# Fused attention and expert layers: first loads reordered over two queues, gate of the first batch moved, products of ones added

### What does this kernel compute?

```python
# x: 4 batches x 512 tokens x 256 features, float32
x = layernorm(x + gla(x))        # gated linear attention, 4 heads
x = layernorm(x + moe(x))        # 8 experts, top 2, and a shared one
x = layernorm(x + ssd(x))        # state space layer
x = layernorm(x + mlp(x))        # gated MLP, 1024 hidden
# gla:
q, k = x @ Wq, x @ Wk
gk = log_sigmoid(x @ Wgk1 @ Wgk2 + bgk2) / 16
o = recurrence(q, k, x @ Wv, gk)          # decay exp(cumsum(gk))
g = x @ Wg
out = (o / rms(o) * g_norm_weight * silu(g)) @ Wo
```

### Which lines change?

The gate constants, the bias and the norm weight are issued from ScalarE's queue, and SyncE begins with the activations of batch 0. TensorE's first wait is for the two gate matrices alone. The value and gate weights are split apart from the output weight. The activations of batch 1 are issued behind the first piece of the expert weights, the tokens behind all four pieces, and the wait for the tokens stands at the first addition that reads them. ScalarE does the gate of batch 0 (absolute value, exponential, logarithm) ahead of its loop. TensorE multiplies ones by ones (128x128 float32, into PSUM bank 7, which nobody reads there) 1, 12, 6, 6 and 6 times at five of its early waits.

```diff
--- before.py
+++ after.py
@@ -190,12 +190,13 @@
             return hf_v.at(u, j - 1 if u >= LAST_UNITS and (u > LAST_UNITS or j > 0) else j)
         DN = ps[:, 7, :].rearrange("p (t d) -> p t d", t=UT)
 
-        in_qk, in_w, in_const, in_tokens = (ctx.semaphore("gla_" + n) for n in ("in_qk", "in_w", "in_const", "in_tokens"))
+        in_gate, in_qk, in_w, in_const, in_tokens = (
+            ctx.semaphore("gla_" + n) for n in ("in_gate", "in_qk", "in_w", "in_const", "in_tokens"))
         absorbed, absorbed_pool = ctx.semaphore("gla_absorbed"), ctx.semaphore("gla_absorbed_pool")
         consts, wgk_ps, w_scaled, w_hi, w_lo = (
             ctx.semaphore("gla_" + n) for n in ("consts", "wgk_ps", "w_scaled", "w_hi", "w_lo"))
         in_x = sig("in_x", 16)
-        QK_PARTS, W_PARTS, C_PARTS = 2, 3, 5
+        GATE_PARTS, QK_PARTS, W_PARTS, C_PARTS = 2, 2, 2, 4
 
         z_ps, q_ps, k_ps, v_ps = sig("z_ps", 1), sig("q_ps", 1), sig("k_ps", 1), sig("v_ps", 4)
         a_ps, kt_ps, o_ps, s_ps = sig("a_ps", 4), sig("kt_ps", 3), sig("o_ps", 4), sig("s_ps", 3)
@@ -240,13 +241,6 @@
 
         @block.sync
         def _(sp):
-            sp.dma_start(wgk1T, dram["Wgk1T"]).then_inc(in_const, 16)
-            sp.dma_start(wgk2, dram["Wgk2"]).then_inc(in_const, 16)
-            sp.dma_start(bgk[:, :], dram["bgk2"].rearrange("(p o) -> p o", o=1)).then_inc(in_const, 16)
-            for k in range(2):
-                sp.dma_start(gnorm[k * DV:(k + 1) * DV, :],
-                             dram["gnorm"].rearrange("(p o) -> p o", o=1)).then_inc(in_const, 16)
-
             def load_x(b):
                 sp.dma_start(xT[:, :, :], dram["xT"][:, b * SEQ:(b + 1) * SEQ].rearrange("(c p) t -> p c t", p=P))\
                   .then_inc(in_x.sem, 16)
@@ -270,13 +264,18 @@
             for i, n in enumerate(("Wv", "Wg")):
                 sp.dma_start(vgw[:, :, i, :], dram[n].rearrange("(c p) n -> p c n", p=P)).then_inc(in_w, 16)
             sp.dma_start(stage[:, W_O:W_ALL].rearrange("p (c n) -> p c n", c=V // P),
-                         dram["Wo"].rearrange("(c p) n -> p c n", p=P)).then_inc(in_w, 16)
+                         dram["Wo"].rearrange("(c p) n -> p c n", p=P)).then_inc(in_const, 16)
             sp.dma_start(factors[:, :], dram["norm_w"]).then_inc(in_later, 16)
             sp.dma_start(router[:, :, :], dram["router"].rearrange("(c p) e -> p c e", p=P)).then_inc(in_router, 16)
-            sp.dma_start(x[:, :, :], dram["x"].rearrange("(t p) d -> p t d", p=P)).then_inc(in_tokens, 16)
             for q in range(PIECES):
                 sp.dma_start(w_moe[2][:, q * PIECE:(q + 1) * PIECE], dram["w_moe"][:, q * PIECE:(q + 1) * PIECE])\
                   .then_inc(in_moe[q], 16)
+                if q == 0:
+                    sp.wait_ge(x_lo.sem, x_lo.at(0, 1))
+                    load_x(1)
+            sp.dma_start(x[:, :, :], dram["x"].rearrange("(t p) d -> p t d", p=P)).then_inc(in_tokens, 16)
+            sp.wait_ge(x_lo.sem, x_lo.at(1, 1))
+            load_x(2)
             sp.dma_start(small["cw"][:, :, :], dram["conv_w"].rearrange("(j p) k -> p j k", p=P))\
               .then_inc(arrived["in_small"], 16)
             sp.dma_start(small["cb"][:, :], dram["conv_b"].rearrange("(j p) -> p j", p=P), allow_slow_non_contiguous=True)\
@@ -287,9 +286,8 @@
             for n, source in (("a_log", "A_log"), ("dt_bias", "dt_bias")):
                 sp.dma_start(small[n][:, :], dram[source].rearrange("(o h) -> o h", o=1).to_broadcast([P, dram[source].shape[0]]))\
                   .then_inc(arrived["in_small"], 16)
-            for b in range(1, BATCH):
-                sp.wait_ge(x_lo.sem, x_lo.at(b - 1, 1))
-                load_x(b)
+            sp.wait_ge(x_lo.sem, x_lo.at(2, 1))
+            load_x(3)
             for b in range(BATCH):
                 for half in range(2):
                     unit_weights(2 * b + half)
@@ -437,13 +435,21 @@
             prime(act, x_hi, gate_act, e_ready, e_step, khi_act, kdec_act, qd_act, vg_sb, gs_sb, kt_sb, sq_sb, ot_hi, x_out,
                   mx_hi, lg_act, ratio_act, wt_act, hs_act, h_hi, y_act)
 
+            act.dma_start(wgk1T, dram["Wgk1T"]).then_inc(in_gate, 16)
+            act.dma_start(wgk2, dram["Wgk2"]).then_inc(in_gate, 16)
+            act.dma_start(bgk[:, :], dram["bgk2"].rearrange("(p o) -> p o", o=1)).then_inc(in_const, 16)
+            for k in range(2):
+                act.dma_start(gnorm[k * DV:(k + 1) * DV, :],
+                              dram["gnorm"].rearrange("(p o) -> p o", o=1)).then_inc(in_const, 16)
             act.wait_ge(in_x.sem, in_x.at(0, 16))
             act.activation(xs[0], xT[:, :, :], ACT.Copy).then_inc(x_hi.sem, 1)
             act.wait_ge(w_scaled, 1)
             act.wait_ge(in_qk, 16 * QK_PARTS)
             act.activation(w[0][:, 0:W_VG], stage[:, 0:W_VG], ACT.Copy).then_inc(w_hi, 1)
+            act.wait_ge(in_w, 16 * W_PARTS)
+            act.activation(w[0][:, W_VG:W_O], stage[:, W_VG:W_O], ACT.Copy).then_inc(w_hi, 1)
             act.wait_ge(w_scaled, 2)
-            act.activation(w[0][:, W_VG:], stage[:, W_VG:], ACT.Copy).then_inc(w_hi, 1)
+            act.activation(w[0][:, W_O:], stage[:, W_O:], ACT.Copy).then_inc(w_hi, 1)
 
             def experts_hi(b, q):
                 if b != 0:
@@ -634,6 +640,14 @@
                     last = act.activation(x[:, u * UT + t, :], acc[:, t, :], ACT.Identity, bias=mnb[:, t:t + 1],
                                           scale=mrs[:, t:t + 1])
                 last.then_inc(y_act.sem, 1)
+
+            gate_abs(0)
+            gate_exp(0)
+            gate_log(0)
+
+            def later(b):
+
+                return b if b > 0 else BATCH
 
             for p in range(FIRST, LAST):
                 decayed_queries(p, 3)
@@ -675,8 +689,8 @@
                 unit_ratio(p, 0)
                 hidden_hi(p - 1, 1, 8)
                 later_hi(p - 1, 2)
-                gate_abs(p + 2)
-                gate_exp(p + 2)
+                gate_abs(later(p + 2))
+                gate_exp(later(p + 2))
                 keys_to_tokens(p + 1, 0)
                 gate(p, 0, 0)
                 unit_weights(p, 0)
@@ -689,7 +703,7 @@
                 hidden_hi(p, 0, 1)
                 decayed_queries(p + 1, 1)
                 gate(p, 0, 2)
-                gate_log(p + 2)
+                gate_log(later(p + 2))
                 gate(p, 0, 3)
                 experts_hi(p + 1, 1)
                 normalized(p, 2)
@@ -736,19 +750,20 @@
             dve.tensor_tensor(xs[1], xT[:, :, :], xs[0].bitcast(F32), ALU.subtract).then_inc(x_lo.sem, 1)
             dve.wait_ge(w_hi, 1)
             dve.tensor_tensor(w[1][:, 0:W_VG], stage[:, 0:W_VG], w[0][:, 0:W_VG].bitcast(F32), ALU.subtract).then_inc(w_lo, 1)
-            dve.wait_ge(in_w, 16 * W_PARTS)
+            dve.wait_ge(w_hi, 2)
+            dve.tensor_tensor(w[1][:, W_VG:W_O], stage[:, W_VG:W_O], w[0][:, W_VG:W_O].bitcast(F32),
+                              ALU.subtract).then_inc(w_lo, 1)
             dve.wait_ge(in_const, 16 * C_PARTS)
 
             dve.tensor_scalar(stage[:, W_O:W_ALL], stage[:, W_O:W_ALL], gnorm[:, 0:1], None,
                               ALU.mult).then_inc(w_scaled, 1)
-            dve.wait_ge(w_hi, 2)
-            dve.tensor_tensor(w[1][:, W_VG:], stage[:, W_VG:], w[0][:, W_VG:].bitcast(F32), ALU.subtract).then_inc(w_lo, 1)
+            dve.wait_ge(w_hi, 3)
+            dve.tensor_tensor(w[1][:, W_O:], stage[:, W_O:], w[0][:, W_O:].bitcast(F32), ALU.subtract).then_inc(w_lo, 1)
             dve.wait_ge(in_router, 16)
             dve.tensor_copy(r2[:, :, 0:EXPERTS], router[:, :, :]).then_inc(r2_ready, 1)
             dve.wait_ge(r2_ready, 1)
             dve.tensor_tensor(r2[:, :, EXPERTS:], router[:, :, :], r2[:, :, 0:EXPERTS].bitcast(F32),
                               ALU.subtract).then_inc(r2_ready, 1)
-            dve.wait_ge(in_tokens, 16)
             dve.wait_ge(consts, 13)
 
             def later_lo(b, n):
@@ -882,6 +897,8 @@
             def residual(b, t):
                 if not runs(b):
                     return
+                if b == 0 and t == 0:
+                    dve.wait_ge(in_tokens, 16)
                 dve.wait_ge(y_ps.sem, y_ps.at(b, t + 1))
                 dve.wait_ge(x_out.sem, x_out.at(b, t - 1))
                 dve.tensor_tensor(res[:, t % 2, :], Y, x[:, b * TILES + t, :], ALU.add).then_inc(res_v.sem, 1)
@@ -1082,10 +1099,18 @@
         def _(pe):
             prime(pe, z_ps, q_ps, k_ps, v_ps, a_ps, kt_ps, o_ps, s_ps, t_ps, y_ps, mx_ps, lg_ps, wt_ps, gu_ps, dn_ps)
 
-            pe.wait_ge(in_const, 16 * C_PARTS)
+            def stay_awake(n):
+
+                for _ in range(n):
+                    pe.matmul(ps[:, 7, 0:P], ones[:, :], ones[:, :], start=True, stop=True)
+
+            pe.wait_ge(consts, 5)
+            stay_awake(1)
+            pe.wait_ge(in_gate, 16 * GATE_PARTS)
             for c in range(DC):
```

(6 more changed lines are left out.)

### What does the profiler show before the change?

One profiled execution on the slowest core, in us unless ns is written; L12 is line 12 of the kernel. 1 busy time (PEld: TensorE's weight loads), 2 busy tenths in 40 slices (PEclk: granted clock), 3 DMA queues, 4 the chain that ended last, 5 costly groups with the idle time before them and its releaser, 6 DMA issues.

```text
span 704.0 us, 13170 instructions
## 1 busy us (share of the span) xinstructions
PE 622.1 (88%) x4344; PEld 555.3 (79%) x4344; DVE 488.7 (69%) x1074; ACT 445.9 (63%) x841; POOL 338.7 (48%) x387
## 2 busy tenths in 40 slices
PE   3686799999999999989277999999999999999994
PEld 2465688998898989989145778989988899889993
DVE  2468877778777766746374997788788787666752
ACT  3587565566646454556476878767886679767442
POOL 1375853556345634424475866544544355733210
PEclk9989999999999999999698999999999999999998
DMA  7600201010101010134000000000000000000000
GB/s 247 219 32 0 80 13 61 2 60 2 43 21 62 1 61 2 62 143 202 1 1 0 1 1 2 1 1 2 13 19 2 1 1 16 17 1 1 32 2 30
DMA packets 12739, 25.62 MB, mean 36 GB/s; under 512 B 4257, under 2 KB 9729, under 8 KB 11393
## 3 DMA queue, kind: packets, MB, share of 16 engines
q1 hardware_dynamic: 12672, 24.78, 9.9%
HBM read 22.62 MB, written 2.16 MB: 35 GB/s over the span
## 4 chain that ended last, share of the span: by engine, by line
PE 37%; DVE 7%; issue 3%; ACT 3%; DMA 0%; POOL 0%; ACTq 0%; DVEq 0%; POOLq 0%
PE ssd_ps L73 7%; PE ssd_ps L75 7%; PE ssd_ps L74 7%; PE ssd_ps L2365 6%; PE ssd_ps L2290 3%; DVE ssd_cv L1918 3%; PE ssd_ps L2278 1%; PE ssd_ps L2301 1%; PE ssd_ps L2309 1%; PE ssd_ps L2269 1%; DVE ssd_m L1940 1%; PE ssd_ps L2270 1%; PE ssd_ps L2235 1%; PE ssd_ps L2185 1%; PE ssd_ps L2333 1%
## 5 line engine op out<-in xcount | busy, mean ns | idle before, releaser
L73 PE MATMUL gla_ps<-x_hi,w_moe_hi 128*128 128x256 f32 x320 | 93.9, 294 | 1.0 <-issue 0.5
L75 PE MATMUL gla_ps<-x_hi,w_moe_lo 128*128 128x256 f32 x320 | 90.0, 281 | 0.0
L74 PE MATMUL gla_ps<-x_lo,w_moe_hi 128*128 128x256 f32 x320 | 89.8, 281 | 0.0
L385 POOL TENSOR_TENSOR moe_hf<-moe_hf,moe_spread 128x256 f32<-128x256 f32 x64 | 49.3, 772 | 80.8 <-DVE moe_hf L954 68.4
L73 PE MATMUL ssd_ps<-mlp_x_hi,w_mlp_hi 128*128 128x256 f32 x256 | 75.5, 295 | 5.3 <-issue 5.3
L75 PE MATMUL ssd_ps<-mlp_x_hi,w_mlp_lo 128*128 128x256 f32 x256 | 71.3, 278 | 0.0
L74 PE MATMUL ssd_ps<-mlp_x_lo,w_mlp_hi 128*128 128x256 f32 x256 | 71.2, 278 | 0.0
L615 ACT ACTIVATE moe_hs<-gla_ps 128x256 f32<-128x256 f32 x80 | 30.7, 384 | 63.5 <-PE gla_ps L75 63.4
L73 PEld LDWEIGHTS gla_ps<-x_hi,w_moe_hi 128*128 128x128 f32 x320 | 60.7, 190 | 4.7 <-DVE x_lo L905 1.8
L954 DVE TENSOR_TENSOR moe_hf<-gla_ps,moe_hs 128x256 f32<-128x256 f32 x80 | 33.9, 424 | 44.0 <-ACT moe_hs L615 40.3
L74 PEld LDWEIGHTS gla_ps<-x_lo,w_moe_hi 128*128 128x128 f32 x320 | 60.8, 190 | 0.2
(11 more groups left out here) (295 smaller groups left out, 2162.0 us busy)
## 6 DMA issues: line engine op xcount, KB each, us to landing
moe_spread<-kept SPq DMA_DIRECT2D x8, 1024.0 KB, 4.7
w_moe_raw<-in_w_moe SPq DMA_DIRECT2D x4, 960.0 KB, 12.6
w_mlp_raw<-in_w_mlp SPq DMA_DIRECT2D x1, 3072.0 KB, 12.7
gla_xT<-in_xT SPq DMA_DIRECT2D x4, 512.0 KB, 4.0
x_tokens<-in_x SPq DMA_DIRECT2D x1, 2048.0 KB, 10.5
out_x<-mlp_acc SPq DMA_DIRECT2D x8, 256.0 KB, 2.1
w_ssd_raw<-in_w_ssd SPq DMA_DIRECT2D x1, 1288.0 KB, 6.1
w_ssd_out_raw<-in_w_ssd_out SPq DMA_DIRECT2D x1, 512.0 KB, 6.9
```

The lines of the kernel that those rows point to most:

```text
L73: pe.matmul(out, a[0], b[0], start=start, stop=False)
L74: pe.matmul(out, a[0], b[1], start=False, stop=False)
L75: return pe.matmul(out, a[1], b[0], start=False, stop=stop)
L385: pool.tensor_tensor(hf[:, j % 2, :], hf[:, j % 2, :], spread[:, j - SHARED, :], ALU.mult).then_inc(hw_p.sem, 1)
```

### How long did it take before?

| | before |
|---|---|
| median of 3 runs | 707.2 us (706.49 to 708.22) |
| profiled execution: time, span | 705.77 us, 704.0 us |
| mean granted TensorE clock | 0.972 of full speed |
| busy TensorE | 622.1 us (88%) |
| busy VectorE, ScalarE, GpSimd | 488.7, 445.9, 338.7 us |

### What did the forecast say?

No engine is full in the first 40 us; later TensorE is the bound (172.36 us busy in 180 us). Terms 2.8 + 2.5 + 4.2 - 1 = 8.5 us gain gave 698.5 us, range 694.5 to 703.5 us.

### What happened to the run time?

Faster: a run takes 0.52% less time than it did.

The changed kernel took 704.43 us (median of 8 runs, 700.66 to 705.82) against 707.71 us (8 runs, 706.49 to 709.06) for the kernel before: a ratio of 0.9948 with a 95% interval of 0.9926 to 0.9971. It is faster by 3.3 us. The forecast was 698.5 us, with a range of 694.5 to 703.5 us.

What follows compares the result with a forecast made beforehand.

Steps and rivals of the forecast that it cites:

- The front starts 2.8 us earlier: Pipeline fill, batch 0: with SyncE beginning with its activations, they are split near 5.2 us, 2.8 us earlier; gate product follows.
- The ones cost about 1 us: TensorE's early waits: products of ones lie largely in the wait for split weights, may run past it by 1 us.
- Tokens' wait and early logarithm bring 2.5 us: Chain gate, decays, queries, keys: VectorE's token wait and the logarithm's wait behind the first value copy go; 2.5 us gain.
- The wait for batch 1 brings 4.2 us: ScalarE, until 35.16 us: activations of batch 1, issued some 20 us earlier, arrive in time; its 4.24 us wait goes.
- The shift reaches the end whole: After the fill, TensorE is the bound, so whatever the fill gives up shifts all that follows and reaches the end whole.

### Why was the prediction right in direction and wrong in size?

The direction was right and the size was not: 8.5 us forecast, 3.3 us measured (707.71 to 704.43 us). The main cause of the measured gain is that batch 1 enters the pipeline earlier: ScalarE no longer waits for its activations and splits them at 30.85 us, against 35.16 and 34.55 us in two executions of the kernel before, and 3.3 to 3.6 us of this stand at 250 us; with like executions side by side, 3.6 us reach the end. The early issue of the load is not the only way to this: with it put back batch 1 is split at 33.16 us, still 1.4 to 2.0 us earlier, and the kernel is as fast (704.73 us). The main cause of the missing 5 us is that the reordered front, booked at 4.3 us, moved nothing at the scaled queries of batch 0, which start at 27.05 and 27.38 us before and at 27.00 and 26.99 us after the change. Half rate below is products that start 0.43 us apart (granted clock 0.5, 1.2 GHz), full rate 0.23 us (clock 1.0, 2.4 GHz). Each number of a variant comes from one traced execution, if it is not called the time of the kernel.

- **The front starts 2.8 us earlier: wrong.** The prediction moved the activations of batch 0 and took the gate product to follow. The activations were split 1.7 us earlier (6.22 against 7.94 us), but the next step needs the gate weight too, and the two small gate matrices, issued from ScalarE's queue at 2.2 to 3.1 us behind the first large loads, took 3.7 and 4.6 us to land (1.6 us each before). TensorE started the gate weight at 7.27 us instead of 5.08, and the weights were split at 8.99 us instead of 8.90. With the matrices issued first from SyncE's queue they took 1.7 and 1.6 us, the queries started 2.1 us earlier (24.91 us), and the kernel took 701.08 us. The Trainium skill, page "DMA: Bandwidth & Descriptors", section "Issuing engines are not separate DMA queues", says that transfers run on the same 16 DMA engines and interleave, whichever engine issued them; the landing times agree, as the other queue did not spare the two matrices the wait behind the large loads.
- **The ones cost about 1 us: right in size, partly by luck.** The prediction had them run 1 us past the wait for the weights. The weights were ready at 10.96 us and the ones ended at 13.38 us, 2.4 us past it, though the twelve took only 4.96 us; the gate product then ran at full rate and made up the rest. On balance the gate's absolute value came 0.92 us later than without ones (14.81 against 13.89 us). All of it is the twelve: without them alone it started at 13.85 us. The early full rate did not last to where it was wanted.
- **Tokens' wait and early logarithm bring 2.5 us: right at the logarithm, wrong behind it.** The logarithm started at 17.48 us instead of 19.81, 2.33 us earlier. But the chain from the gate was not what the scaled queries waited for: in the kernel before its exponential was done at 24.46 us, and they started at 27.05 us behind TensorE's product of the queries, which stands behind the groups of value products in TensorE's order. The second of these groups waits until ScalarE has copied the first out of PSUM. That this copy would wait for the early logarithm the prediction named as a part of the cost; here it took all of the gain, as the copy came at 18.01 us (17.90 before) and the second group at 18.73 us (18.64 before). From 19.5 to 26.2 us TensorE then ran at half rate, as the kernel before did until 25.9 us. The size of that comes from two kernels which stood within 0.05 us of each other at the gate: without any ones the rate fell and the queries started at 26.08 us, without the twelve ones it was full from 18.1 us on and they started at 23.35 us, 2.7 us earlier. The account closes on one kernel: with the gate matrices first, without ones, and with the full rate held through this stretch, the queries started at 22.21 us, 4.8 us earlier than in the changed kernel, which is 2.1 us for the matrices and 2.7 us for the rate (the cost of the ones is gone as soon as the matrices come early: 12.73 and 12.76 us at the gate without and with them). The forecast for the front was 2.8 and 2.5 less 1, 4.3 us.
- **The wait for batch 1 brings 4.2 us: right in size at its place, smaller behind it.** The wait is gone, the split of batch 1 started 4.31 us earlier, and 3.34 us of that stand at 250 us; against the second execution of the kernel before, where the wait was 3.30 us, it is 3.71 us at the split and 3.6 us at 250 us. The step that was missed is what VectorE does at that time. It was still at the low part of the keys, and its subtraction for batch 1 took 2.31 us beside GpSimd. With the load put back the subtraction started 0.66 us sooner behind its split and took 1.22 us; the split came 2.31 us later than in the changed kernel, the gate's absolute value of batch 1 only 0.74 us later and the split of batch 2 0.06 us later. That kernel took 704.73 us and was 0.15 us ahead at 250 us, after 0.29 us at the scaled queries of batch 0. So in the changed kernel the early issue of this load is worth nothing that can be measured.

  The rest of the change brings batch 1 in earlier too: with the load put back it is split at 33.16 us, against 35.16 before, since SyncE, rid of the five small loads, issues it at 25.66 us instead of 28.34. And from the end of the subtraction to the gate's absolute value it took 2.0 us at full rate, where the kernel before took 3.1 us with products at half rate from 38.2 to 43.8 us. In the kernel before, the same early load alone is enough for all of the gain: 701.36 us, ratio 0.9926 (0.9902 to 0.9951), though 2.6 and 1.5 us of its lead stood at the queries in its two executions and came with an earlier rise of the rate.

  The Trainium skill, page "SBUF — State Buffer", section "SBUF: two separate sides", says that VectorE with two SBUF inputs and a GpSimd instruction that reads SBUF hold a shared port pair in turn, each for a whole instruction; the trace agrees, as VectorE's masked queries took 4.19 us (0.68 with the load put back) and ended 0.5 us behind the GpSimd instruction of 5.29 us that had started before them.
- **The shift reaches the end whole: right through the part where TensorE is full.** The lead was 3.34 us at 102 us and 3.34 us at 250 us. The first pair of traces then shows 3 us lost until 419 us, at a granted clock of 0.83 and 0.69 in two stretches where the kernel before had 1.00 and 0.81. The change is not needed for that: a second execution of the kernel before had 0.83 and 0.69 there as well, and the same 3 us. Like with like, that one against the changed kernel, the lead is 3.56 us at 419 us (422.59 and 419.03) and 3.6 us in the span (707.2 and 703.6), close to the 3.3 us of the medians.

Two small slips of the prediction change nothing: 8.5 us less than 707.2 us is 698.7 and not 698.5 us, and twelve products at 0.6 us are 7.3 and not 7 us.

What stays open is why the rate falls or holds near 18 us. It fell behind an idle time of TensorE of 2.14 to 3.15 us in the five executions of the changed kernel and its variants in which it had been full before; in the other two, which rose only about that idle time (1.40 and 1.68 us), it stayed full, until 50.8 and 28.4 us. No run varied this idle time alone. The groups of six ones were not taken away alone either: without any ones the rate was full from 25.1 to 53.3 us, as in the changed kernel from 26.2 to 54.1 us, but with the gate matrices first it fell at 30.8 us without ones and not with them. The variants other than that with the late load had ratios of 0.9913 to 0.9941 against 0.9948 of the changed kernel, with intervals that overlap, so that what each is worth at the end is read from the traces and not settled by the medians.

### What carries over to other kernels?

When a wait on a chain is removed, look first whether the next shared step waits for that chain at all: here the scaled queries waited for TensorE's products, and 2.3 us won on the gate bought nothing. When loads are reordered, ask of every step which of its inputs comes last after the change, the small ones too: 24 KB of gate matrices behind the large loads held the front for 2.1 us. A wait that is removed lets an engine start something earlier beside another, so look at what runs there then before the whole wait is booked as gain. Before a loss or gain of some tenths of a per cent is read out of a pair of traces, set the same instruction in both side by side at several places, and take a second execution of the kernel before.

### What did the runs show of the hardware?

- The rate of the products near the start changes from execution to execution with the same instructions: it rose at 25.9 and 28.1 us in the kernel before, and at 15.0 and 18.5 us with the same TensorE instructions and another order of loads. The Trainium skill, page "TensorE: Matmul & The Clock Gate", section "What's actually happening", calls the number of slow matmuls at a kernel's start run-variable; the runs agree.
- The profile gives a granted clock of 1.00 from the start on, in the kernel before for 11 to 25 us too, although its products before the first rise at 25.9 us started 0.43 us apart as at a clock of 0.50. Near the start the distance between starts is what tells the rate.
- The same span lost 1.5 us near 250 us and about 1.5 us at the change of layers in one execution of an unaltered kernel, and neither in another. That is as much as the effect that was to be measured.
